# Starting an attention kernel's first sequence with one head pair, and computing the other projections between its steps

## What was changed

Q, K and V of sequence 0 are computed head pair by head pair. Before attention stand the 16 input tiles, half of each fold (the columns of head pairs 0 to 3), K of head pairs 0 and 1, and Q and V of head pair 0. The rest becomes filler in sequence 0's half of the loop: Q and V of head pair 1, the second halves of the folds, Q, K and V of head pairs 2 to 7, and all of sequence 1's input, spread between them. The weights are loaded in halves in the new order. Sequence 0's steps run through all eight query blocks of one head pair before the next pair (its Q comes from SBUF, its output goes to DRAM pair by pair); sequence 1 keeps the old order. The output projection and feed-forward begin with sequence 1's half. Each half of the loop has a filler rate of its own: by the sizes in the code about 1,580 units over 248 turns (6.4 a turn) and about 1,230 over 250 (4.9 a turn), with 90 units set aside for the tail.

The diff, cut to its core:

```diff
-        w_tok["wq0"] = P.dma("G", qw["wq0"], wq_sb[:, :, 0:512], wsrc("wq", 0, 512))
-        w_tok["wq1"] = P.dma("G", qw["wq1"], wq_sb[:, :, 512:1024], wsrc("wq", 512, 1024))
-        w_tok["wl"] = P.dma("G", qw["wl"], wl_sb[:], wsrc("wl"))
-        w_tok["wkT"] = P.dma("G", qw["wkT"], wkT_sb[:], wsrc("wkT"))
+        load_half("wl", wl_sb, "wl", 0)
+        load_half("wkT", wkT_sb, "wkT", 0)
+        load_half("wkT", wkT_sb, "wkT", 1)
         w_tok["bkv"] = P.dma("G", qw["fk"], bkvb[:], dbcols[:, 8:24])
-        w_tok["wvT"] = P.dma("G", qw["wvT"], wvT_sb[:], wsrc("wvT"))
+        load_half("wq", wq_sb, "wq", 0)
+        load_half("wvT", wvT_sb, "wvT", 0)
+        load_half("wvT", wvT_sb, "wvT", 1)
+        load_half("wl", wl_sb, "wl", 1)
+        load_half("wq", wq_sb, "wq", 1)
...
-        w_tok["wkl"] = fold(wkT_sb, "wkT", wkl_sb)
...
-        w_tok["wvl"] = fold(wvT_sb, "wvT", wvl_sb)
...
+        for t in range(4):
+            tile0(t)
+        for i in range(NCH):
+            run(fold_group("k", wkT_sb, wkl_sb, i, 0))
+            tile0(4 + i)
+        fold_bias("k", 0)
+        for sl, t in ((0, 12), (1, 13), (2, 14)):
+            run(k_group(0, sl, sl, 0))
+            tile0(t)
+        run(q_group(0, 0, 0, 0))
+        tile0(15)
+        run(k_group(0, 3, 3, 0))
+        for sl in range(1, 4):
+            run(q_group(0, sl, sl, 0))
+        for sl in range(4):
+            run(k_group(0, sl, sl, 1))
+        for i in range(NCH):
+            run(fold_group("v", wvT_sb, wvl_sb, i, 0))
+        fold_bias("v", 0)
+        for sl in range(4):
+            run(v0_group(sl, 0))
...
+        def v0_group(sl, j):
...
+                    for tt in (2 * i, 2 * i + 1):
+                        for k in range(NCH):
+                            r = t.matmul(pa[:, tt * 128:(tt + 1) * 128], xfm[sl][:, k, tt * 128:(tt + 1) * 128],
+                                         wvl_sb[:, k, j * 128:(j + 1) * 128], start=(k == 0), stop=(k == NCH - 1))
...
+        def head_pair(j):
+            out = []
+            for sl in range(4):
+                out += k_group(0, sl, sl, j) if j > 1 else []
+                out += q_group(0, sl, sl, j)
+                out += v0_group(sl, j)
+            return out
...
+        filler += head_pair(1)
+        need[1] = len(filler)
+        for n, wT, dst in (("k", wkT_sb, wkl_sb), ("v", wvT_sb, wvl_sb)):
+            for i in range(NCH):
+                filler += fold_group(n, wT, dst, i, 1)
+            add(lambda n=n: fold_bias(n, 1), 1.0)
...
+        for j in range(2, 8):
+            filler += head_pair(j)
+            need[j] = len(filler)
...
+            while ones and (j == 7 or cost0() < whole * j / 8.0):
+                filler += ones.pop(0)
...
-        add(ffn_begin)
+        add(ffn_begin, 0.0, lambda: clock["m"] >= NM // 2)
...
-            seq, r = divmod(u, 64)
-            tq, j = divmod(r, 8)
-            return u, s, seq, tq, j
+            if u < 64:
+                return u, s, 0, u % 8, u // 8
+            return u, s, 1, (u - 64) // 8, u % 8
...
-        rate = total / (NM - 24.0)
+        rate0 = total0 / (NM // 2 - 8.0)
+        rate1 = (total1 - 90.0) / (NM // 2 - 6.0)
...
+            while m % 32 == 0 and n_all - len(filler) < (n_in if m == NM // 2 else need.get(m // 32, 0)):
+                credit -= pop()
             qk(2 * m)
             qk(2 * m + 1)
+            rate = rate0 if m < NM // 2 else rate1
```

More of the change, by code:

```diff
@@ L98, in build_nc @@
         k_sb = at("k_sb", 49152, [NCH, T], BF16)
+        wkT_sb = at("wkT_sb", 65536, [NCH, D], BF16)
         v_sb = at("v_sb", 81920, [NCH, VJ], BF16)
[L100 to L113, removed]
+        wvT_sb = at("wvT_sb", 98560, [NCH, D], BF16)
@@ new lines, in build_nc @@
+        X0 = 115200
+        xfm = [at("xfm%d" % i, X0 + 8192 * i, [NCH, SLT], BF16) for i in range(4)]
+        X1 = 147968
+        wl_sb = at("wl_sb", X1, [NCH, D], BF16)
+        q0_sb = [at("q0_sb%d" % i, 164352 + 4096 * i, [T], BF16) for i in range(2)]
+        p_sb = [at("p_sb%d" % i, 172544 + 2048 * i, [1024], BF16) for i in range(4)]
+        xst = [at("xst%d" % i, 180736 + 4096 * i, [D], F32) for i in range(3)]
+        xn = [at("xn%d" % i, 193024 + 2048 * i, [D], BF16) for i in range(2)]
@@ new lines, in build_nc @@
+        kq = [at("kq%d" % i, 197120 + 1024 * i, [SLT], BF16) for i in range(4)]
+        vout = [at("vout%d" % i, 201216 + 2080 * i, [NCH, 130], BF16) for i in range(2)]
+        u0 = [at("u0_%d" % i, 205376 + 512 * i, [2, 128], BF16) for i in range(4)]
+        xfm += [at("xfm%d" % (4 + i), X1 + 8192 * i, [NCH, SLT], BF16) for i in range(2)]
+        u_sb = [at("u_sb%d" % i, X0 + 4096 * i, [2, D], BF16) for i in range(2)]
+        q_sb = [at("q_sb%d" % i, X0 + 8192 + 8192 * i, [NCH, SLT], BF16) for i in range(2)]
@@ L114, in build_nc @@
+        astk = at("astk_sb", X0 + 24576, [NCH, NA], BF16)
+        bstk = at("bstk_sb", X0 + 26464, [D], BF16)
+        urow = [at("urow%d" % i, X0 + 28544 + 2048 * i, [D], BF16) for i in range(2)]
         wo_sb = at("wo_sb", 0, [NCH, D], BF16)
@@ L116, in build_nc @@
         x2 = [at("x2_%d" % i, 32768 + 4096 * i, [D], F32) for i in range(4)]
[L117 to L124, removed]
+        bo_t = at("bo_t", X1, [D], F32)
+        bb_t = at("bb_t", X1 + 4096, [D], F32)
+        ut = [at("ut%d" % i, X1 + 8192 + 2048 * i, [NCH, 128], BF16) for i in range(2)]
+        x3fm = [at("x3fm%d" % i, X1 + 12288 + 2048 * i, [NCH, 128], BF16) for i in range(2)]
+        xn3 = xn
+        y_sb = [at("y_sb%d" % i, 164352 + 4096 * i, [D], F32) for i in range(2)]
+        tail = {"off": 207424}
         def sm(name, shape, dt):
@@ L171, in build_nc @@
         qc = P.new("qc")
-        qw = {n: P.new("q_" + n) for n in ("wq0", "wq1", "wkT", "wvT", "wl", "wo", "bw", "fk", "fr", "fy")}
+        qw = {n: P.new("q_" + n) for n in ("wq0", "wq1", "wkT0", "wkT1", "wvT0", "wvT1", "wl0", "wl1", "wo",
+                                          "bw", "fk", "fr", "fy")}
         qx = [P.new("qx%d" % i) for i in range(3)]
@@ L178, in build_nc @@
         qvl = [P.new("qvl%d" % i) for i in range(NCH)]
+        qu0 = [P.new("qu0_%d" % i) for i in range(4)]
         qus = [P.new("qus%d" % i) for i in range(2)]
@@ L302, in build_nc @@
         v_ev = {}
+        q0_ev = {}
+        q0_last = {}
         def q_group(seq, sl, f, mo):
             def evict(pa, tok):
+                if seq == 0:
+                    q0_ev[mo, sl] = ev_bias("V", q0_sb[mo % 2][:, sl * SLT:(sl + 1) * SLT], pa, bcols[:, mo:mo + 1],
+                                            0.125, tok, q0_last.get(mo - 2), c_tok)
+                    return q0_ev[mo, sl]
                 s = kq_n["n"] % 4
@@ L359, in k_group, with part, mm, v_group @@
                               lambda k: xfm[f][:, k, :], NCH, evict,
-                              lambda: [xfm_tok[f][i] for i in range(4)] + [w_tok["wkl"]])
+                              lambda: [xfm_tok[f][i] for i in range(4)] + [w_tok["wkl%d" % (mo // 4)]])
         vo_free = [None, None]
-        def v_group(seq, sl, f, tt, jh):
+        def v0_group(sl, j):
+            box = {}
+            def part(i):
+                if i == 0:
+                    box["b"] = next_bank()
+                b = box["b"]
+                pa = bank(b)
+                def mm(t):
+                    for tt in (2 * i, 2 * i + 1):
+                        for k in range(NCH):
+                            r = t.matmul(pa[:, tt * 128:(tt + 1) * 128], xfm[sl][:, k, tt * 128:(tt + 1) * 128],
+                                         wvl_sb[:, k, j * 128:(j + 1) * 128], start=(k == 0), stop=(k == NCH - 1))
+                    return r
+                if i == 0:
+                    P.wait("T", [xfm_tok[sl][x] for x in range(4)], w_tok["wvl%d" % (j // 4)], bfree[b])
+                tok = P.op("T", mm)
+                if i == 1:
+                    dst = v_sb[:, j, sl * 520:(sl + 1) * 520].rearrange("p (a c) -> p a c", c=65)[:, :, 0:64]
+                    v_ev[sl, j] = ev_copy(ev_eng(), dst, pa.rearrange("p (a c) -> p a c", c=64), tok,
+                                          w_tok["vones%d" % (j // 4)])
+                    bfree[b] = v_ev[sl, j]
+            return [(4.0, lambda: part(0), None), (4.0, lambda: part(1), None)]
+        def v_group(sl, f, tt, jh):
             t = sl * 4 + tt
@@ L386, in v_group @@
                               lambda k: wvl_sb[:, k, jh * SLT:(jh + 1) * SLT], NCH, evict,
-                              lambda: [xfm_tok[f][i] for i in range(4)] + [w_tok["wvl"]])
+                              lambda: [xfm_tok[f][i] for i in range(4)] + [w_tok["wvl%d" % jh]])
         def run(quanta):
@@ L406, in ln0, with fold_group, evict, fold_bias @@
                     pre_x(0, t + 3)
[L408 to L431, removed]
-        w_tok["wkl"] = fold(wkT_sb, "wkT", wkl_sb)
-        def fold_bias(c0, dst0):
+        w_tok["vones0"] = P.op("G", lambda g: g.memset(
```

(182 more changed lines are left out.)

82 lines of the change are left out of this document (28 added, 54 removed).

## What the kernel has to compute

```python
def attn(x):                       # 16 heads of 64
    q = heads(x @ Wq + bq)
    k = heads((x @ Wk + bk) @ Wl + bl)
    v = heads((x @ Wv + bv) @ Wl + bl)
    return softmax(q @ k.T / 8) @ v @ Wo + bo
def ffn(x):                        # base + shared low rank + 2 of 6 routed low-rank experts
    ...
x = x + layernorm(attn(layernorm(x)))
x = x + layernorm(ffn(layernorm(x)))
```

## Where the time went without the edit

| What | Value |
|---|---|
| time, median of three runs | 1617.51 us (1616.35 to 1725.72) |
| profiled execution, its time | 1617.34 us |
| profiled execution, span of the slowest core | 1615.8 us |
| spans of all cores | 1605.3 to 1615.8 us |
| TensorE (PE) busy with matmuls | 1377.1 us, 85% |
| ScalarE (ACT) busy | 1072.4 us, 66%; 983.5 us of it the exponentials |
| VectorE (DVE) busy | 646.2 us, 40% |
| GpSimd (POOL) busy | 399.0 us, 25% |
| chain that ended last, by engine | PE 49%, ACT 21%, issue 14%, DVE 8%, DMA 4% |

### Profiler output for the unedited kernel

How to read it: one execution, slowest core, us unless ns; L and a number is a source line. 1 busy time by engine, 2 the same in 40 slices (tenths; PEclk the granted TensorE clock), 3 DMA queues, 4 the chain that set the end, 5 groups by cost and what they waited for, 6 DMA issues and landing times.

```text
span 1615.8 us, 41626 instructions; the slowest of 8 cores (1605.3 to 1615.8 us)
## 1 busy us (share of the span) xinstructions
PE 1377.1 (85%) x16368; PEld 781.5 (48%) x16368; DVE 646.2 (40%) x1559; ACT 1072.4 (66%) x1236; POOL 399.0 (25%) x560
## 2 busy tenths in 40 slices
PE   3569999899999999997898999899988887978763
PEld 1234444455555555554554555555554544545421
DVE  2442221333332332222554555565553433425254
ACT  2121121388888888876787888888778889888621
POOL 2110000211010110001454454545442422315011
PEclk9889999899999999998999999999999999999967
DMA  9940300122333115672214432222111111101110
GB/s 193 186 118 20 98 1 0 55 59 71 48 98 44 57 31 76 108 80 79 86 55 158 156 115 68 80 80 84 57 67 73 47 35 47 67 29 52 40 40 39
DMA packets 65918, 117.10 MB, mean 72 GB/s; under 512 B 22608, under 2 KB 36944, under 8 KB 64704
## 3 DMA queue, kind: packets, MB, share of 16 engines
q1 hardware_dynamic: 57136, 101.39, 21.5%
q0 software_dynamic: 8592, 13.06, 5.9%
HBM read 85.48 MB, written 42.01 MB: 79 GB/s over the span
## 4 chain that ended last, share of the span: by engine, by line
PE 49%; ACT 21%; issue 14%; DVE 8%; DMA 4%; POOL 2%; DVEq 0%; SPq 0%; ACTq 0%; POOLq 0%
PE fb L332 21%; ACT p_sb L847 19%; PE sc L833 9%; PE av L860 7%; PE sc L332 7%; PE av L332 2%; DMA q_scr<-kq 2%; DMA xst<-x 1%; DVE y_sb L752 1%; DMA urow<-u_scr 1%; DVE sty L224 1%; DVE sta L224 1%; PE fb L606 1%; PE fb L670 1%; DVE x L628 1%
## 5 line engine op out<-in xcount | busy, mean ns | idle before, releaser
L847 ACT ACTIVATE p_sb<-sc 128x1024 bf16<-128x1024 f32 x1024 | 983.5, 1038 | 218.3 <-PE sc L835 205.4
L833 PE MATMUL sc<-q_sb,k_sb 64*128 64x256 bf16 x2048 | 357.5, 273 | 82.5 <-ACT p_sb L847 80.1
L860 PEld LDWEIGHTS av<-v_sb,p_sb 128*128 128x128 bf16 x8192 | 317.3, 98 | 134.2 <-issue 51.3
L835 PE MATMUL sc<-q_sb,k_sb 64*128 64x256 bf16 x2048 | 361.7, 275 | 0.0
L860 PE MATMUL av<-v_sb,p_sb 128*128 128x65 bf16 x8192 | 343.4, 194 | 18.3 <-DVE u_sb L882 8.8
L833 PEld LDWEIGHTS sc<-q_sb,k_sb 64*128 64x128 bf16 x2048 | 133.2, 94 | 192.6 <-issue 154.3
L332 PE MATMUL fb<-bw_sb,x3fm 128*128 128x512 bf16 x496 | 138.7, 407 | 9.7 <-DVE hT L218 9.7
L835 PEld LDWEIGHTS sc<-q_sb,k_sb 64*128 64x128 bf16 x2048 | 125.5, 94 | 0.0
L332 PE MATMUL fb<-wo_sb,ut 128*128 128x512 bf16 x464 | 122.0, 390 | 1.4 <-DVE ut L218 1.4
L232 POOL TENSOR_SCALAR rsa<-sta 128x1 f32<-128x1 f32 x32 | 7.2, 226 | 339.6 <-DVE sta L228 319.9
L332 PE MATMUL fb<-xfm,wq_sb 128*128 128x512 bf16 x360 | 90.5, 385 | 0.0
(11 more groups left out here) (175 smaller groups left out, 1477.6 us busy)
## 6 DMA issues: line engine op xcount, KB each, us to landing
xst<-x SPq DMA_DIRECT2D x64, 512.0 KB, 5.8
out<-y_sb SPq DMA_DIRECT2D x32, 512.0 KB, 3.0
q_scr<-kq SPq DMA_DIRECT2D x64, 128.0 KB, 2.6
q_sb<-q_scr SPq DMA_DIRECT2D x8, 1024.0 KB, 7.0
u_scr<-u_sb SPq DMA_DIRECT2D x16, 512.0 KB, 3.1
urow<-u_scr SPq DMA_DIRECT2D x30, 256.0 KB, 3.5
v_scr<-vout SPq DMA_DIRECT2D x16, 260.0 KB, 7.2
v_sb<-v_scr SPq DMA_DIRECT2D x8, 520.0 KB, 6.1
```

The costliest lines, as they stand in the source:

```text
L833: t.matmul(sc[slot][:, ci * 256:(ci + 1) * 256], k_sb[0:64, j, c * 128:(c + 1) * 128], qb[0:64, j, q0:q0 + 256], start=True, stop=True, ti ...
L835: r = t.matmul(sc[slot][:, 512 + ci * 256:512 + (ci + 1) * 256], k_sb[64:128, j, c * 128:(c + 1) * 128], qb[64:128, j, q0:q0 + 256], start ...
L847: exp_tok[g] = P.op("S", lambda a: a.activation(ps[:], sc[slot][:], AF.Exp, bias=-SHIFT, scale=1.0), tok, av_tok.get(g - 4), p0_done)
L860: r = t.matmul(av[:, o:o + 65], ps[:, h * 512 + ci * 256 + qh * 128:h * 512 + ci * 256 + (qh + 1) * 128], v_sb[:, j, c * 130 + h * 65:c * ...
```

## A guess before measuring

TensorE was taken to bound the kernel where the change acts, waiting for input ahead of attention. 112 us to the first exponential + 701 + 643 + 97 = 1553 us, with new joints 1558 us, range 1525 to 1594.

## Measured

Run time stayed within half a per cent, up by 0.49%.

The kernel did not become faster. Its median is 1625.11 us (1621.71 to 1712.59, six runs) beside 1616.86 us for the kernel before in the same session; the ratio is 1.0049, with a 95% interval of 1.0032 to 1.0065, so it is slower by half a per cent.

A forecast was written before the change was run, and what follows sets the result against it.

The forecast's parts named there:

- 97 us of tail: After the loop: the tail, 97 us before the change, stays as it was.
- The first exponential at 112 us: Start of the kernel: some 80 us of TensorE work stand ahead; first exponential at 112 us, 195 us earlier.
- The moved work comes back at TensorE's pace: First half of the loop: 6.4 units a turn make 2.70 us, 691 us for 256 turns, plus some 10 us for V.
- The second half at 2.51 us a turn, 643 us: Second half of the loop: with 4.9 units a turn takes 2.51 us, 643 us in all.
- a few more for the new joints: Joints of the new order: a few us on top of the 1553 us sum, making 1558 us.
- The waits that the even filler closes: In the loop: part of the gain is waits closed by even filler; no separate size given.
- The strongest way to slower: Start and loop: first exponential only at 140 us, TensorE 89% busy, 1250 us of work take 1405; ends about 1640 us.

## Review

### Why the prediction was wrong

The prediction said 1558 us, 3.6% faster: attention begins 195 us earlier, the moved work lengthens the loop by 132 us, and the difference is won. Put as idle time of TensorE, which alone can be won, this is some 28 us ahead of attention (60 us before; 112 us with 80 us of work leave 32) and some 39 us in the loop (133 us before; 1344 us with 1250 us of work leave 94). Measured was 0.5% slower.

**The main cause.** The change moves TensorE's work and takes none away: TensorE was busy for 1377.1 us before and for 1377.2 us after. It can win only time in which TensorE stood idle. What it won at the start, 11 us, it lost at the joint between the two sequences' halves of the loop. Idle time of TensorE, from the windows of both traces:

| Part | Before | After |
|---|---|---|
| ahead of the first exponential | 60 us | 49 us |
| the loop | 133 us | 153 us |
| the tail | 45 us | 47 us |

Within the loop after, 48 us of the 153 lie between 800 and 900 us. There sequence 1's K and V, 8.5 MB, are loaded in one burst, and the loads with which the feed-forward must begin stand behind most of it: SyncE came to the second bias row only at 845 us, this row of 512 KB took 13.7 us to land, and TensorE waited 26.4 us in one piece for the first attention rows. With the bias rows, the first attention rows and the first tiles of x issued ahead of the same burst, the kernel took 0.9912 of the time of the kernel before, 22 us less than the changed kernel; with the reload of K and V left out altogether 0.9899. With the bias rows alone put ahead it took 1.0043, as good as no change: SyncE then asked for the attention rows at 842 us, when it was through with the burst, and they took 10.2 us to land. So the order of the loads at the joint turned a gain of 0.9% into a loss of 0.5%. It is about a third of the 67 us between the predicted 1558 us and the measured 1625 us; the other parts are in the steps below. The Trainium skill says on the page "DMA: Bandwidth & Descriptors", under "Queues, rings and completion order", that on each DMA engine descriptors are consumed in ring order. The traces are in line with it: the same row landed in 9.3 us when it was issued ahead of the burst. Whether the order or the sharing of the DMA engines made it slower behind the burst, no run here separates.

**Step by step.** The prediction's sum was 112 us to the first exponential, 701 us for the first half of the loop, 643 us for the second and 97 us of tail. Measured were 127, 707, 695 and 97 us. A turn of the loop is two exponentials.

- *The first exponential at 112 us* was 14 us too early. The work after the last input tile was sized at 35 us; from that tile's transpose (84.6 us) to the first score products (126.0 us) it took 41 us, and the tile itself came some 8 us later than the sum assumed. (The first exponential of the kernel before, which the prediction put at about 307 us, came at 303.6 us, so less was to be won as well.) TensorE's granted clock was 0.87 and 0.91 in the two stretches of 40 us before it.
- *The moved work comes back at TensorE's pace*, 701 us for the first half, held. With half of the moved products left out the kernel took 52 us less, in one execution, and the turn fell from 2.67 to 2.42 us. Between stops the first half ran as dense as foretold or denser (TensorE 97% busy). That its sum came out within 6 us is luck: two stops (17 us near 250 us, where sequence 1's first input tiles are loaded only when they are needed; 11 us near 805 us, where a V store is waited for) took what the pace had won.
- *The second half at 2.51 us a turn, 643 us*, is the step that failed, by 52 us. 30 us of it are the stop of the exponentials at the joint, which the prediction covered with "a few more for the new joints". It never asked which loads had been spread over the loop by the old order (K and V of sequence 1 over 75 us) and would now come together. The rest is pace: 2.60 us a turn from 1000 to 1400 us (308 exponentials in 400 us); why it is not 2.51 us was not tried.
- *The waits that the even filler closes* closed little: in the feed-forward's stretch, 900 to 1500 us, TensorE was idle for 76 us before and for 65 us after.
- *The strongest way to slower*, a loop in which TensorE is only 89% busy, came true in its number: 1249 us of work in 1402 us is 89%. The prediction gave no wait that would make it so, and held slower for unlikely (0.06). Its other half, a first exponential only at 140 us, did not come true.

**What stays open.** With every named stop attacked and the reload left out, the kernel took 0.9807 of the time of the kernel before, not the 0.964 that the prediction amounts to. 12 us more stood at the joint as a wait for Q, and 14 us at the start; why the feed-forward keeps TensorE idle for a tenth of its stretch was not tried. Taking the two small stops away beside the reordered loads won only 3 to 5 us more, within the intervals of the two; a 16 us wait for K stood at the joint in their place.

### What to carry to other kernels

Where TensorE is busy 85% of the span and the change moves its work, sum the idle time before and ask for each part of it whether it will close; an earlier start is no gain in itself. Then look at every place where an old order spread its loads along the loop: if the new order makes them all due at one point, list what must land first there and issue it first. Spreading the bulk did less (8 to 10 us) than putting a few small loads ahead of it (22 us).

### What was unexpected in the hardware

A stop costs more than its length. At the joint TensorE's granted clock fell to 0.50, which is 1.2 GHz, while it stood, and was still there when work came back (the changed kernel, columns as before):

```profile
850.00:855.00 5.00, 0.00 (x0) 0.00 (x0) 0.00 (x0) 0.00 (x0) 0.00 (x0) 0.50 1.00 298
867.00:870.00 3.00, 2.48 (x19) 1.40 (x20) 0.37 (x1) 0.00 (x0) 0.00 (x0) 0.50 0.84 287
```

Four products took 1.86 us at 867.5 us and 1.04 us at 870.7 us. And issuing a DMA was not always short: SyncE spent 0.3 to 0.4 us on most of them, but 5.1 us on the last of two stores of attention output behind the burst, and 8.1 us on one K load with the burst spread and two more stops taken away, while the DMA engines were full. Whatever SyncE is to issue next waits for that as well.
